# One unit later for the bias of the next batch's values, in the 16-head attention of an eight-part network

**Trace summary.** How to read it: one execution, slowest core, us unless ns; L and a number is a source line. 1 busy time by engine, 2 the same in 40 slices (tenths; PEclk the granted TensorE clock), 3 DMA queues, 4 the chain that set the end, 5 groups by cost and what they waited for, 6 DMA issues and landing times. The chain is left out here.

```text
span 2008.7 us, 28493 instructions
## 1 busy us (share of the span) xinstructions
PE 1794.8 (89%) x10249; PEld 1230.8 (61%) x10260; DVE 1199.9 (60%) x2536; ACT 791.3 (39%) x1585; POOL 233.1 (12%) x244
## 2 busy tenths in 40 slices
PE   5899999999999999995688883779999999998998
PEld 3455557866875884883455552546757667576555
DVE  4533256657657657666767776776666566664422
ACT  2211154345336336334665664634343343432110
POOL 1022221003003003002100002710000000000112
PEclk9899999999999999997899997989999999998999
DMA  6043020000000000002100003030000000000210
GB/s 244 20 147 129 27 75 1 1 11 1 1 1 11 1 1 1 1 1 95 62 14 12 2 2 145 13 109 11 1 11 1 10 3 1 1 1 1 59 45 34
DMA packets 21771, 65.61 MB, mean 33 GB/s; under 512 B 2960, under 2 KB 6000, under 8 KB 19200
## 3 DMA queue, kind: packets, MB, share of 16 engines
q1 hardware_dynamic: 21632, 63.79, 9.0%
HBM read 62.43 MB, written 1.34 MB: 32 GB/s over the span
## 5 line engine op out<-in xcount | busy, mean ns | idle before, releaser
L686 ACT ACTIVATE l1x_probs<-l1x_ps_s,l1x_small 128x640 f32<-128x640 f32 (+1 forms) x128 | 120.1, 939 | 282.0 <-DVE l1x_small L536 282.0
L534 DVE TENSOR_REDUCE l1x_small<-l1x_ps_s 128x1 f32<-128x640 f32 (+1 forms) x128 | 114.0, 891 | 111.0 <-PE l1x_ps_s L767 111.0
L790 PE MATMUL l1x_ps_o<-l1x_v,l1x_probsT 128*128 128x128 f32 x1408 | 177.9, 275 | 0.0
L686 ACT ACTIVATE l3x_probs<-l3x_masked,l3x_small 128x512 f32<-128x512 f32 x128 | 92.7, 725 | 198.9 <-DVE l3x_small L541 198.9
L790 PEld LDWEIGHTS l1x_ps_o<-l1x_v,l1x_probsT 128*128 128x128 f32 x1408 | 167.5, 192 | 1.4 <-issue 1.4
L541 DVE CUSTOM_DVE_ANT_0 l3x_masked<-l3x_ps_s,weights 128x512 f32<-128x512 f32 x128 | 88.2, 692 | 80.0 <-PE l3x_ps_s L764 80.0
L790 PE MATMUL l3x_ps_o<-l3x_v,l3x_probsT 128*128 128x128 f32 x1024 | 136.0, 276 | 0.0
L764 PE MATMUL l1x_ps_s<-l1x_kT,l1x_qT 128*128 128x512 f32 x256 | 134.5, 608 | 0.0
L764 PE MATMUL l3x_ps_s<-l3x_kT,l3x_qT 128*128 128x512 f32 x256 | 131.8, 597 | 0.0
L790 PEld LDWEIGHTS l3x_ps_o<-l3x_v,l3x_probsT 128*128 128x128 f32 x1024 | 124.6, 192 | 1.5 <-issue 1.4
L1181 PE MATMUL l0f_ps_u<-l0f_xnT,weights 128*128 128x512 f32 (+1 forms) x272 | 124.5, 603 | 0.0
(11 more groups left out here) (412 smaller groups left out, 3472.1 us busy)
## 6 DMA issues: line engine op xcount, KB each, us to landing
l0f_gate<-l0f_gate_rows SPq DMA_DIRECT2D x32, 256.0 KB
weights<-in_ctxT SPq DMA_DIRECT2D x10, 512.0 KB, 4.1
weights<-in_l0f_d SPq DMA_DIRECT2D x1, 2176.0 KB, 23.5
weights<-in_l0f_g SPq DMA_DIRECT2D x1, 2112.0 KB, 15.4
weights<-in_l0f_u SPq DMA_DIRECT2D x1, 2112.0 KB, 19.8
l0x_ctxT<-in_ctxT SPq DMA_DIRECT2D x4, 512.0 KB, 9.0
l0x_ctx<-in_ctx SPq DMA_DIRECT2D x4, 512.0 KB, 9.7
weights<-in_l1x_wq SPq DMA_DIRECT2D x1, 2048.0 KB, 8.5
```

The source lines that it names most:

```text
L534: c = link(nc.vector.tensor_reduce(negmax[:, u:u + 1], ps_s[:, u % 2, 0:keys(j)], AX_X, ALU.max, negate=True))
L686: nc.scalar.activation(probs[:, u % 2, 0:keys(j)], src, ACT.Exp, bias=negmax[:, u:u + 1], scale=query_rs(u) if rope else -1.0, accum_out=r ...
L790: last = nc.tensor.matmul(ps_o[:, h, :], probsT[:, u % 2, k, :], v[:, k, g * HD:(g + 1) * HD], start=(k == 0), stop=(k == n - 1))
```

**Starting point.**

| | before |
|---|---|
| time, median of 3 runs | 2010.87 us (2009.54 to 2013.14) |
| profiled execution: its own time / its span | 2010.51 / 2008.7 us |
| TensorE (PE) busy | 1794.8 us (89%) |
| VectorE (DVE) busy | 1199.9 us (60%) |
| ScalarE (ACT) busy | 791.3 us (39%) |
| L1856, maximum, DVE | 128 instructions, 83.7 us, mean 687 ns; idle before them 28.1 us |
| L1992, exponential, ACT | 128 instructions, 92.6 us, mean 724 ns; idle before them 71.3 us |
| L1818, bias of the values from `ps_m`, DVE | 6 instructions, median 692 ns |
| TensorE in the stretch 1009 to 1224 us | 176.22 us busy of 215, granted clock 0.97 to 1.00 |

**Task.**

```python
def _L2_xattn_ref(x, cond, mask, wq, bq, wk, bk, wv, bv, wo, bo):
    q = _w8a8_linear(x, wq, bq).reshape(B, N, H, D).transpose(0, 2, 1, 3)
    k = (cond @ wk.T + bk).reshape(B, L, H, D).transpose(0, 2, 1, 3)
    v = (cond @ wv.T + bv).reshape(B, L, H, D).transpose(0, 2, 1, 3)
    scores = jnp.einsum('bhnd,bhld->bhnl', q, k) * inv_sqrt_d + mask[:, None]
    attn = jax.nn.softmax(scores, axis=-1)
    o = jnp.einsum('bhnl,bhld->bhnd', attn, v)
    o = o.transpose(0, 2, 1, 3).reshape(B, N, C)
    return _w8a8_linear(o, wo, bo)
```

**Change tried.** VectorE runs `take_values` two steps behind the unit in which TensorE makes the values, and no longer one. It then stands behind the maximum of unit 20 (or of unit 0 of the next batch) and, since these steps are even, with no copy of probabilities between. Nothing else moves, and no instruction is added or left out. It acts on six instructions, two for each of batches 1 to 3.

```diff
@@ -1930,8 +1930,9 @@
                     maximum(s)
                 if s >= 2 and s % 2 and s - 2 < UT:
                     take_probs(s - 2)
-                if kind == "v":
-                    take_values(tb, a)
+                if tasks.get(s - 2, (None,))[0] == "v":
+                    _, vb, half = tasks[s - 2]
+                    take_values(vb, half)
                 if kind == "q":
                     take_queries(tb)
                 if kind == "o":
```

**Predicted.** No engine is full; an ordered chain of scores, maxima, exponentials and transposes sets the pace. Five places at 0.5 to 0.6 us and one at 0 to 0.3 us add 2.5 to 3.3 us: 2013.7 us, range 2010.6 to 2016.6.

**After the run.** The edit hardly moved the run time (+0.36%).

The changed kernel takes 2018.01 us (median of 6 runs, 2016.10 to 2020.24) against 2010.72 us (6 runs, 2009.54 to 2013.14) of the kernel before: ratio 1.0036, 95% interval 1.0023 to 1.0049, which is 4.6 to 9.9 us more. That is slower, and above the range that was forecast. The profiled execution took 2017.25 us, at a mean granted clock of 0.961 (before: 0.963).

What follows compares the result with a forecast made beforehand.

Steps and rivals of the forecast that it cites:

- the bias was hidden: On VectorE, the 0.69 us bias fills a gap before the next scores; moving it lets no maximum start earlier.
- the size of the chain's part: Over the six moved places: five at 0.5 to 0.6 us, one at 0 to 0.3 us, together 2.5 to 3.3 us slower.
- the late second maximum: On VectorE, behind the moved bias, a group's second maximum and all behind it come 0.6 to 0.69 us later.
- the late bank: TensorE's next task, or the keys in second halves of batches 1 and 2, waits for the bank, about 0.5 us late.
- The strongest way to slower: Late maximum and late bank each cost, about 1.1 us at five places: 2016.5 us; slower by over 0.2% had chance 0.28.
- the sum ended with the chain: For the whole kernel, only the six places were summed, 2.5 to 3.3 us, about 0.15%; nothing was added elsewhere.

**Why the prediction was wrong.**

Predicted were 2013.7 us (2010.6 to 2016.6), most likely within 0.2% of before; measured were 2018.0 us, 0.36% more than before. The change moves six instructions, the first and the second half of the values of batches 1, 2 and 3.

**The main cause.** About 3.2 of the 7.2 us come from the chain of scores, maxima and exponentials, which the moved bias delays at six places. The rest, about 4 us (1.4 to 6.7 by the interval of the ratio), goes with TensorE's clock: it was at 1.2 GHz instead of 2.4 GHz for longer, in stretches whose instructions are the same. The mean granted clock of the runs fell from 0.963 to 0.960, which over 2016 us is up to 6 us. In the profiled execution TensorE was at 1.2 GHz for 161.0 us against 151.7 us before. Of the 6.8 us by which that execution was longer, 0.8 us were there ahead of anything changed, 3.1 us came in the changed attention, about what the six places took, and 2.9 us behind it, where 1.2 GHz lasted 5.9 us longer. One fall in a later attention shows it alone: the same scores took 1.91 instead of 1.02 us, and the kernel lost 1.6 us there.

**Right: the bias was hidden, and nothing was to be gained.** Before, it stood in a gap between the values (which VectorE had waited 1.46 and 2.23 us for) and the next scores (0.41 us of further waiting). After, VectorE waits 2.56 us at the same place, and the first maximum starts 1.21 us behind its scores in both kernels.

**Right: the size of the chain's part.** The prediction gave 0.5 to 0.6 us at each of five places and 0 to 0.3 us at the sixth, 2.5 to 3.3 us together. The starts of the scores show 0.59, 0.60, 0.60, 0.66, 0.66 and 0.11 us, which is 3.2 us: near the upper end, with two places a little above their bound.

**Partly right: how the chain is delayed.** The prediction named two causes at each place, the late second maximum and the late bank. With an equally long spare addition in the bias's new place and the bias left at its old one, the first halves cost 0.59 us each and the second halves with keys behind them nothing. With only TensorE's task held back and VectorE's program as before, the first halves cost 0.26 us and the second halves 0.69 us. So the first halves are the maxima's, the second halves the keys' on the late bank, and the two do not add up where both act (0.59 us, not 0.85). The strongest way to slower, that both are paid at every place for 2016.5 us, did not happen; that its time lies nearest to the measured one is chance.

**Wrong: the sum ended with the chain.** The step that failed is the silent one: that the time outside the six places stays as it was. The prediction put it at nothing without a reason and had no term for the clock, neither in the sum nor in the range; it measured about 4 us. Yet the profile of before showed a mean clock of 0.963, a clock of 0.98 over this attention and 0.96 ahead of it and behind it. Moving the first halves alone cost the chain 1.8 us and the kernel 6.8 us at a clock of 0.9604; the second halves alone 1.4 us and 0.8 us (-1.0 to 2.4) at 0.9638. Three spare additions at the start of the attention, 1.2 us in the chain, cost 0.2 us at 0.9643. Holding TensorE's task back cost 2.2 us in the chain and 6.2 us in all at 0.9594. Over the eight kernels timed here (the change, and seven with a part of it or another delay), those with a clock of 0.961 or below lost 1.7 to 5.0 us beyond the chain, and those at 0.962 or above between -1.0 and 0.0 us. A delay in the chain is thus not paid one for one: in the five kernels with the lower clock it was exceeded, in the other three not.

**Tested and not borne out: that a mere later start brings the loss.** A shift of 1.2 us ahead of all six places, by three spare additions, left the clock at 0.9643, no lower than before. In its profile the 1.24 us were taken back by a fall of the clock at 1142 us that the kernel before has and this one has not (-1.33 us). A shift of the 3.2 us of the whole change was not tried.

**Open.** Why a delay of 0.6 us makes the falls of the clock more on the average of many runs was not found. The first half of batch 3, moved alone, has a fall at 1197 us in its profile that the profiles of the kernel before, of the one with the three spare additions and of the one with the second halves alone do not have; the weighted values there took 1.72 instead of 1.07 us. But the idle time of TensorE just before was 2.04 us in the one and 2.03 us in the kernel before, so the nearest instructions do not decide it alone. Nor is it fixed for a kernel: with the first half of batch 1 moved, runs lay between 2008.28 us at 0.964 and 2014.50 us at 0.960. The Trainium skill, "TensorE: Matmul & The Clock Gate", section "What's actually happening", says that the gate is set by how busy the engine has been recently, in a rhythm that runs free of the kernel's start. The traces agree: in each of the nine profiles the stretches at 1.2 GHz begin on one even grid in time, and its place against the start of the program differs from profile to profile (in the one of before and the one with the three spare additions it is the same). That the same idle time brings a fall in one profile and none in another would follow from where it lies on that grid; no run tested this. Each kernel was profiled once, so where the stretches lie in the other runs isn't known; only the mean clock of every run is. Over the nine profiles the start of the changed attention alone, behind the same program, varies between 1007.17 and 1012.92 us, so a part of the 4 us may be chance, with 5 or 6 runs of a kernel above all. That the clock's stretches make up the remainder rests on the mean clocks of eight kernels and on single traces, and is not proved to the microsecond.

**What to carry to other kernels.**

Before moving an instruction off a busy-looking spot, look at what ended the wait on both sides of it: an instruction that stands between two waits is free. Behind the first result of a group, 0.69 us of it cost 0.6 us where the next scores waited for the last maximum, and nothing where a long task (the keys) stood in between. Where several kinds of task share one bank and the next one waits for its release, a late copy can be paid on TensorE as well (0.26 us with a short task behind it, 0.69 us with the keys), but the two costs overlap.

When TensorE's granted clock is below 1 in parts of the profile, give the range of a forecast a term for it. Here delays of 0.6 to 3.2 us in the chain ended as 0.2 to 7.2 us.

**What the runs showed of the hardware.**

- A delay of 0.6 us by VectorE, at one place (the first half of the values of batch 3), went with 2.6 us in the whole (interval 0.8 to 4.4 us) and a mean clock of 0.9609 instead of 0.9630.
- One stretch at the lower clock among the scores cost the chain about 1.4 us: the starts of the scores show +1.35 us at 1197 us for the kernel after, and -1.36 us at 1146 us, where the kernel before lost it and the other did not. One in a later attention cost 1.6 us, behind idle times of TensorE of 0.56 and 1.48 us that brought no fall in the profile of before.
- Runs of the kernel before with the same granted clock of 0.964 lay between 2008.13 and 2012.84 us, more than the 2 us that the rounding of the clock to 0.001 can hide. So the mean clock alone doesn't give the time; that it matters where the slow stretches fall is likely and was not shown.
